# A fused attention and FP4 feed-forward kernel: the first seven slots written out in a new order

### Which function is being tuned?

```python
h = layernorm(x)                                 # x: [8, 128, 256]
q, k, v = h @ Wq, ctx @ Wk, ctx @ Wv             # 16 heads of 128, ctx: [8, 128, 128]
q, k = rmsnorm(q, gq), rmsnorm(k, gk)
x = x + (softmax(q @ k.T / sqrt(128)) @ v) @ Wo
y = layernorm(x)
gate, up, down = fp4_decode(codes) * scales      # 256 -> 2048 -> 256, blocks of 32
x = x + (gelu_tanh(y @ gate.T) * (y @ up.T)) @ down.T
```

### What does the change do?

The loop over slots now starts at slot 7 on every engine, and what the slots before it did is written out call by call, in another order on each engine. The same calls are made in sum. Beside this:

- Keys of tasks 1 and 2 are projected into the two score banks, so the first three key projections wait for no normalisation.
- The ring of turned keys has four places where it had two.
- The splits have a semaphore each, and each step of the layernorm statistics too; loads are issued in another order, all four `wk` pieces early.
- The FP4 scales come chunk by chunk: chunk c is loaded once the exponentials of task 3+3c are done. Before, all were loaded behind the last `m` product.
- The decode of chunk 0 begins in slot 7 (it was 8), and the multiplications of chunks 0 and 1 on POOL in slots 12 and 24 (they were 11 and 23).
- `hidden_high` counts differently. The last `downs` of each half increments `summed` and not `down`; the count that tiles from 29 on wait for is now one lower, and tile 29 waits for `summed`.

```diff
-        k_ring = sb("k_ring", [P, 2, 2, 512], F16)
+        k_ring = sb("k_ring", [P, 4, 2, 512], F16)
...
-        GPSIMD_LOWS = ("wq2", "wq3")
+        GPSIMD_LOWS = ("wk3", "wq2")
...
+        LEAD = 7
+        NK = 4
...
+        def k_bank(t):
+            return S_BANK[t - 1] if t in (1, 2) else K_BANK
...
             sp.wait_ge(m_prod, MG)
-            for i in range(8):
-                sp.dma_start(scale_f[16 * i:16 * i + 16, :],
-                             scales[i:i + 1, :].broadcast_to([16, NF])).then_inc(scales_in, 16)
+            for c in range(CH):
+                sp.wait_ge(exps, 4 + 3 * c)
+                cols = slice(CW * c, CW * c + CW)
+                for i in range(8):
+                    sp.dma_start(scale_f[16 * i:16 * i + 16, cols],
+                                 scales[i:i + 1, cols].broadcast_to([16, CW])).then_inc(scales_in[c], 16)
...
             def keys_high(t):
                 act.wait_ge(k_turned, t + 1)
-                need(act, scores, t - 1)
+                need(act, scores, t - NK + 1)
...
             def hidden_high(u):
                 act.wait_ge(hidden, u + 1)
                 if u < 2:
                     act.wait_ge(mixed, NS - 1 + u)
+                elif u - 2 == last_tile(0):
+                    act.wait_ge(summed, 2)
                 else:
-                    act.wait_ge(down, u - 1)
+                    act.wait_ge(down, u - 1 - (u - 2 > last_tile(0)))
...
             def project_keys(t):
-                need(pe, k_normed, t)
-                need(pe, k_squared, t)
+                if t >= 3:
+                    pe.wait_ge(k_normed, t if t > 3 else 1)
+                    pe.wait_ge(k_squared, t if t > 3 else 1)
...
-            for s in range(FIRST, LAST):
+            project_keys(0)
+            project_keys(1)
+            project_keys(2)
+            ln_turn(0)
+            turn_keys(0)
+            project_keys(3)
+            project_queries(0)
+            m_product(0)
+            m_product(1)
+            turn_keys(1)
+            score(0)
+            sum_queries(0)
+            project_queries(1)
+            project_keys(4)
+            m_product(2)
+            turn_keys(2)
+            m_product(3)
+            project_queries(2)
+            sum_queries(1)
+            turn_keys(3)
+            score(1)
+            m_product(4)
+            m_product(5)
...
+            for s in range(LEAD, LAST):
```

More of the change, by code:

```diff
@@ L149, in xattn_ffn @@
         w_in = {n: sem(f"{n}_in") for n in W_NAMES}
-        gains_in, codes_in, scales_in = sem("gains_in"), sem("codes_in"), sem("scales_in")
+        gains_in, codes_in = sem("gains_in"), sem("codes_in")
+        scales_in = [sem(f"scales{c}_in") for c in range(CH)]
         out_done = sem("out_done")
         const_done, gain_done = sem("const_done"), sem("gain_done")
-        dve_self = sem("dve_self")
         pool_self = sem("pool_self")
-        w_hi = sem("w_hi")
+        hi_done = {n: sem(f"{n}_hi_done") for n in W_NAMES[:-3]}
         lo_done = {n: sem(f"{n}_lo_done") for n in W_NAMES[:-3]}
+        ln_stat, ln_mean = sem("ln_stat"), sem("ln_mean")
         ln_var, ln_rstd, ln_norm = sem("ln_var"), sem("ln_rstd"), sem("ln_norm")
@@ L179, in head_piece, with split_of @@
             return w[..., 512 * g:512 * g + 512]
[L181 to L187, removed]
+        def split_of(name, full, hi, lo, cols, scale):
+            return name, full[..., cols], hi[..., cols], lo[..., cols], scale
+        splits = [split_of("ct_a", ct_f, ct_hi, ct_lo, slice(0, 2 * T), S_C),
+                  split_of("wk0", wk_f, wk_hi, wk_lo, slice(0, 512), S_W),
+                  split_of("wq0", wq_f, wq_hi, wq_lo, slice(0, 512), S_W),
+                  split_of("wk1", wk_f, wk_hi, wk_lo, slice(512, 1024), S_W),
+                  split_of("wq1", wq_f, wq_hi, wq_lo, slice(512, 1024), S_W),
+                  split_of("wk2", wk_f, wk_hi, wk_lo, slice(1024, 1536), S_W),
+                  split_of("wk3", wk_f, wk_hi, wk_lo, slice(1536, 2048), S_W),
+                  split_of("wq2", wq_f, wq_hi, wq_lo, slice(1024, 1536), S_W),
+                  split_of("wq3", wq_f, wq_hi, wq_lo, slice(1536, 2048), S_W),
+                  split_of("cx_a", cx_f, cx_hi, cx_lo, slice(0, 2 * CD), S_C),
+                  split_of("ct_b", ct_f, ct_hi, ct_lo, slice(2 * T, B * T), S_C),
+                  split_of("cx_b", cx_f, cx_hi, cx_lo, slice(2 * CD, B * CD), S_C)]
         order = {piece[0]: n for n, piece in enumerate(splits)}
-        GPSIMD_LOWS = ("wq2", "wq3")
+        GPSIMD_LOWS = ("wk3", "wq2")
         MG = H // 2
-        FIRST, LAST = -3, NS + 4
+        LAST = NS + 4
+        LEAD = 7
+        NK = 4
         def valid(t):
@@ L244, in slot_part @@
         def slot_part(s):
-            for c, base in ((0, 8), (1, 19), (2, 30)):
+            for c, base in ((0, 7), (1, 19), (2, 30)):
                 if base <= s < base + 6:
@@ L251, in slot_weights @@
         def slot_weights(s):
-            for c, base in ((0, 11), (1, 23)):
+            for c, base in ((0, 12), (1, 24)):
                 if base <= s < base + 12:
@@ L282, in load_wq, with load_ct, load_cx, load_x @@
                 load(f"wq{g}", head_piece(wq_f, g), head_piece(wq_v, g))
+            def load_ct(a, b):
+                load("ct_b" if a else "ct_a", ct_f[:, T * a:T * b], ctx_t[:, T * a:T * b])
+            def load_cx(a, b):
+                load("cx_b" if a else "cx_a", part(cx_f[:, CD * a:], (b - a) * CD, (b - a, CD)),
+                     ctx.rearrange("(b t) c -> t b c", t=T)[:, a:b, :])
+            def load_x():
+                sp.dma_start(x_sb[:, 2:B, :], x_v[:, 2:B, :]).then_inc(x_in[1], 16)
+            def load_wv():
+                load("wv", wv_f, wv_t)
             def load_wo(i):
@@ L286, in load_wo @@
                      wo_v[:, 8 * i:8 * i + 8, :])
-            load("ct_a", ct_f[:, 0:2 * T], ctx_t[:, 0:2 * T])
             load_wk(0)
+            load_ct(0, 2)
+            load_wk(1)
+            load_wk(2)
             load_wq(0)
-            load_wk(1)
+            load_wk(3)
             load_wq(1)
-            load_wk(2)
-            load("wv", wv_f, wv_t)
             load_wo(0)
+            load_wv()
             load_wq(2)
-            load_wk(3)
+            load_x()
+            load_cx(0, 2)
+            load_cx(2, B)
             load_wq(3)
-            sp.dma_start(x_sb[:, 2:B, :], x_v[:, 2:B, :]).then_inc(x_in[1], 16)
-            cx_v = ctx.rearrange("(b t) c -> t b c", t=T)
-            load("cx_a", part(cx_f, 2 * CD, (2, CD)), cx_v[:, 0:2, :])
+            load_ct(2, B)
             load_wo(1)
-            load("ct_b", ct_f[:, 2 * T:], ctx_t[:, 2 * T:])
-            load("cx_b", part(cx_f[:, 2 * CD:], (B - 2) * CD, (B - 2, CD)), cx_v[:, 2:B, :])
             for g in range(NG):
@@ L342, in low @@
                 name, src, hi, lo, _ = splits[order[piece]]
-                pool.wait_ge(w_hi, order[piece] + 1)
+                pool.wait_ge(hi_done[name], 1)
                 nc.gpsimd.tensor_tensor(lo, src, hi, ALU.subtract).then_inc(lo_done[name], 1)
@@ L399, in _ @@
             ln_root(0)
-            for s in range(FIRST, LAST):
+            key_root(0)
+            low("wk3")
+            key_root(1)
+            square_low(0)
+            key_root(2)
+            key_root(3)
+            low("wq2")
+            query_root(0)
+            square_low(1)
+            key_root(4)
+            ln_root(1)
+            query_root(1)
+            square_low(2)
+            ln_norm_tile(2)
+            ln_norm_tile(3)
+            normalise_weights(0)
+            query_root(2)
+            normalise_weights(1)
+            key_root(5)
+            square_low(3)
+            ln_root(2)
+            query_root(3)
+            square_low(4)
+            ln_norm_tile(4)
+            key_root(6)
+            normalise_weights(2)
+            query_root(4)
+            normalise_weights(3)
+            square_low(5)
+            ln_norm_tile(5)
+            key_root(7)
+            square_low(6)
+            query_root(5)
+            normalise_weights(4)
+            key_root(8)
+            ln_root(3)
+            ln_norm_tile(6)
+            query_root(6)
+            square_low(7)
+            normalise_weights(5)
+            key_root(9)
+            ln_norm_tile(7)
+            query_root(7)
+            for s in range(LEAD, LAST):
                 if valid(s - 1):
@@ L478, in keys_high @@
                 act.wait_ge(k_turned, t + 1)
-                need(act, scores, t - 1)
-                nc.scalar.activation(k_ring[:, t % 2, 0, :], T_BANK[:, :], ACT.Copy, scale=S_K).then_inc(kt_hi, 1)
+                need(act, scores, t - NK + 1)
+                nc.scalar.activation(k_ring[:, t % NK, 0, :], T_BANK[:, :], ACT.Copy, scale=S_K).then_inc(kt_hi, 1)
             def square_keys(t):
@@ L489, in queries_high @@
                 act.wait_ge(q_proj, t + 1)
+                if t == 0:
+                    act.wait_ge(gain_done, 1)
```

(290 more changed lines are left out.)

75 lines of the change are left out of this document (9 added, 66 removed).

### What does the profiler show before the change?

One profiled execution on the slowest core, in us unless ns is written; L12 is line 12 of the kernel. 1 busy time (PEld: TensorE's weight loads), 2 busy tenths in 40 slices (PEclk: granted clock), 3 DMA queues, 4 the chain that ended last, 5 costly groups with the idle time before them and its releaser, 6 DMA issues.

```text
span 370.8 us, 8364 instructions
## 1 busy us (share of the span) xinstructions
PE 331.3 (89%) x3076; PEld 245.1 (66%) x3076; DVE 272.4 (73%) x576; ACT 231.3 (62%) x559; POOL 222.1 (60%) x226
## 2 busy tenths in 40 slices
PE   1675778699997999999999998899999999999983
PEld 0464657588886888888888875655565665655642
DVE  3676589889997999899999986677369557833323
ACT  4487579579996989999899996423244343332311
POOL 1256589677775988979889786378208615540000
PEclk9999899989999999999999999999999999999999
DMA  7975889300000000000000000000000000000011
GB/s 231 403 272 209 203 100 127 44 3 3 3 2 2 3 2 3 2 1 4 1 4 2 2 2 3 0 3 0 0 2 0 2 0 2 0 2 0 3 57 57
DMA packets 8167, 16.26 MB, mean 44 GB/s; under 512 B 832, under 2 KB 6080, under 8 KB 7744
## 3 DMA queue, kind: packets, MB, share of 16 engines
q1 hardware_dynamic: 7568, 15.47, 16.3%
q10 hardware_dynamic: 560, 0.26, 0.2%
HBM read 14.68 MB, written 1.05 MB: 42 GB/s over the span
## 4 chain that ended last, share of the span: by engine, by line
PE 71%; DVE 10%; issue 8%; ACT 4%; DMA 3%; POOL 3%; SPq 1%; DVEq 0%; ACTq 0%; POOLq 0%
PE bank L878 20%; PE bank L879 20%; PE bank L880 20%; PE bank L928 3%; PE bank L937 3%; DMA stage<-wo 3%; PE bank L901 3%; ACT prob L472 2%; DVE kn L640 1%; DVE m_lo L629 1%; SPq L276 1%; DVE kms L678 1%; DVE bank L647 1%; POOL xn L376 1%; DVE k_ring L683 1%
## 5 line engine op out<-in xcount | busy, mean ns | idle before, releaser
L472 ACT ACTIVATE prob<-bank,neg_top,q_rstd 128x128 f32<-128x128 f32 x128 | 57.0, 469 | 0.4 <-DVE neg_top L652 0.4
L392 POOL TENSOR_TENSOR ffn<-stage,sc_hi 128x512 f16<-128x512 f16 (+1 forms) x30 | 32.0, 1081 | 41.5 <-DVE stage L736 37.6
L365 POOL TENSOR_TENSOR q_rstd<-qms,mhalf 128x4 f32<-128x4 f32 x32 | 34.2, 1069 | 28.0 <-DVE qms L695 27.4
L519 ACT ACTIVATE prob<-bank 128x512 f32<-128x512 f32 x32 | 19.1, 596 | 50.7 <-PE bank L880 50.7
L878 PE MATMUL bank<-xt_hi,ffn 128*128 128x512 f16 x128 | 48.5, 379 | 1.5 <-ACT prob L519 1.5
L880 PE MATMUL bank<-xt_hi,ffn 128*128 128x512 f16 x128 | 48.5, 379 | 0.0
L879 PE MATMUL bank<-xt_lo,ffn 128*128 128x512 f16 x128 | 48.5, 379 | 0.0
L879 PE MATMUL bank<-xt_lo,wq_hi 128*128 128x128 f16 x256 | 45.2, 221 | 2.5 <-issue 2.5
L761 DVE SCALAR_TENSOR_TENSOR bank<-bank,prob 128x512 f32<-128x512 f32 x32 | 22.3, 697 | 32.8 <-ACT prob L519 32.7
L878 PE MATMUL bank<-xt_hi,wq_hi 128*128 128x128 f16 x256 | 45.2, 221 | 0.6 <-DVE q_ring L668 0.6
L880 PE MATMUL bank<-xt_hi,wq_lo 128*128 128x128 f16 x256 | 45.2, 221 | 0.0
(11 more groups left out here) (113 smaller groups left out, 1027.5 us busy)
## 6 DMA issues: line engine op xcount, KB each, us to landing
stage<-packed SPq DMA_DIRECT2D x1, 3072.0 KB, 10.0
stage<-scales SPq DMA_DIRECT2D x8, 384.0 KB, 16.9
stage<-wq SPq DMA_DIRECT2D x4, 512.0 KB, 7.5
stage<-wo SPq DMA_DIRECT2D x2, 1024.0 KB, 10.3
stage<-wk SPq DMA_DIRECT2D x4, 256.0 KB, 6.5
stage<-wv_t SPq DMA_DIRECT2D x1, 1024.0 KB, 8.9
out<-x_sb SPq DMA_DIRECT2D x8, 128.0 KB, 1.8
x_sb<-x SPq DMA_DIRECT2D x1, 768.0 KB, 10.0
```

The costliest lines, as they stand in the source:

```text
L365: nc.gpsimd.tensor_tensor(q_rstd[:, t % 4, :], qms[:, t % 4, :], mhalf[:, 0:HG], ALU.pow).then_inc(q_rstd_done, 1)
L392: ins = nc.gpsimd.tensor_tensor(dst[:, :, k], mags[:, :, k], sc[:, k].unsqueeze(1).broadcast_to([P, 2, b - a]), ALU.mult)
L472: ins = nc.scalar.activation(prob[:, t % 2, h], S_BANK[t % 2][:, h], ACT.Exp, scale=q_rstd[:, t % 4, i:i + 1], bias=neg_top[:, t % 4, i:i ...
L519: nc.scalar.activation(prob[:, u % 2, :], bank[GATE[u % 2]][:, :], ACT.Gelu_apprx_tanh, scale=1.0 / (S_F * S_X)).then_inc(gelued, 1)
```

### How long did it take before?

| | |
|---|---|
| time before, median of 3 (lowest to highest) | 374.31 us (373.79 to 374.78) |
| the profiled execution: its time, its span | 372.74 us, 370.8 us |
| busy in the span: PE, DVE, ACT, POOL | 331.3, 272.4, 231.3, 222.1 us |
| chain that ended last | PE 71%, DVE 10%, issue 8%, ACT 4%, DMA 3%, POOL 3% |

### Faster or slower?

Faster: a run takes 7.3% less time than it did.

The changed kernel takes 346.14 us (median, 345.51 to 347.42) against 374.05 us of the kernel before, timed beside it: a ratio of 0.9273, 95% interval 0.9239 to 0.9308. The profiled span went from 370.8 to 343.8 us, 27.0 us less. I had said 361.0 us, with a range of 355 to 367: the direction was right, the gain is twice what I forecast.

The account below looks back on a forecast made before the run. PE was taken to bound the middle, from 81.89 us, with no engine full before that; 374.3 - 9.5 (start) - 4.0 (end) = 360.8, stated as 361.0 us, range 355.0 to 367.0.

Parts of the forecast that it names:

- PE waits for normalised keys because there is one key bank, and the order puts splits and `m` work ahead: Start, to slot 7: PE waited 13.5 us in eight waits; score banks, deeper ring and new order remove most.
- DVE has its first input at about 4 us and 59 us of work, so slot 7 can't start before about 63 us: Start: a floor of about 63 us on when slot 7 begins, against 81.89 us in the kernel before.
- Four engines that wait in order won't fill completely, I take half of the 19 us: Start: of the 19 us between the 63 us floor and 81.89 us, half is gained, 9.5 us.
- Chunked scales move the same bytes, off this path: Start: loading the scales by chunk moves the same bytes off the path, with no gain counted for it.
- the sum: Whole kernel: 374.3 us less 9.5 at the start and 4.0 at the end, 360.8, stated as 361.0 us.
- PE is busy without a gap from 81.89 us: Middle, from the slot-7 body: PE bounds at 5.74 us a slot, so start gains reach the end one for one.
- The right count gives about 4 us at the end: Last three feed-forward tiles: of PE's three 1.5 us waits the first two go, some tenths stay; about 4 us off.
- The deeper ring: Start: more places for turned keys, with score banks and new order, take away most key waits; no size of its own.

### Why was the prediction right about the direction and wrong about the size?

**Main cause.** The gain is made where the kernel starts, and it is DVE's idle time there. The first softmax weights are turned at 33.93 us and no longer at 44.01, and those of slot 7 at 61.24 us and no longer at 81.75: 20.5 of the 27.0 us of span. From its first input to that point DVE was idle for 18.8 us before (58.82 us busy from 4.15 to 81.75) and is idle for 1.4 us now (54.27 us busy from 5.62 to 61.24). So 17.4 us are idle time filled and 4.5 us less busy time, less 1.5 us because the first input comes later. It takes two things together, keys of three tasks projected ahead into free banks, and calls written in an order that uses them. With the old loops back and the banks kept the kernel took 364.2 us, with the banks taken away and most of the order kept 359.4 us, with both 346.1 us (before 374.05). A one-bank order better than the one tried may lose less. Up to the first turned weights neither gave anything alone: 44.96 us with the banks in the old order, 47.28 us with the new order and one bank, 33.93 us with both. From there to slot 7 the new order takes 27.31 us, with or without the early banks, where the old one takes 34.68 us with the scales by chunk. Most of that is work moved and not work sped up: in this stretch DVE had 73 instructions, 32.2 us busy, in the old order, and has 65, 26.9 us, in the new one, because the others already ran in its idle time ahead of the first turned weights.

**"PE waits for normalised keys because there is one key bank, and the order puts splits and `m` work ahead": right.** The 13.5 us of such waits are 1.7 us in the changed kernel. With one bank in the new order the first four keys go one by one through square, sum, root and normalisation, normalised at 13.1, 19.3, 29.8 and 34.1 us; of the first of these steps, 6.1 us, DVE is busy for 2.3 us.

**"DVE has its first input at about 4 us and 59 us of work, so slot 7 can't start before about 63 us": the first step that failed, worth some 3 us.** I took the busy time of the slow start, 59 us of DVE and 56 us of PE, for a fixed amount of work. It isn't. DVE was busy for 58.82 us with 129 instructions and is for 54.27 us with 128, and although its first input comes 1.5 us later, slot 7 is reached at 61.24 us. Of these 4.5 us, 1.9 lie in ten small instructions (`kms`, 128x4) that took 5.4 us in all before and 3.5 us after, and 0.9 in one large split, `cx_lo`, that is now made behind this point. For the rest I have no row of its own; it would fit that two 128x512 instructions back to back start 0.60 us apart though each lasts 0.68 us, so that one behind a gap counts for more. On PE 545 matmuls are 55.90 us busy before and 50.76 us after, and a part of that is the clock: it was 0.95 in the mean from 44 to 82 us before and is 1.00 in the stretch that answers to it. In the kernel before, the eight f32 matmuls of two `m` products took 3.58 us at 39 us, at a granted clock of 0.52, and 1.89 us at 31 us. The Trainium skill says in "Perfetto Trace Analysis", section "Identifying the Most-Contended Engine", that matmul busy share is not a good measure of the distance to the roofline, because matmuls are pipelined, and to use the busy share of the weight loads and the achieved share of the peak instead. This case does not decide it: over the span PE went from 89% to 95% busy and its weight loads from 66% to 70%, and the 39.5 us in which PE was not busy before are more than the 27.0 us gained.

**"Four engines that wait in order won't fill completely, I take half of the 19 us": the second step that failed, and the main miss, some 8 of the 11 us.** DVE, the one that bounds, did fill: from its first input at 5.6 us to slot 7 at 61.24 us it was busy 54.3 of 55.6 us, 98%. I had no row behind the half. The start gave 20.5 us where I had 9.5.

**"Chunked scales move the same bytes, off this path": wrong.** Before, PE stood for 2.46 us at 70.9 us with no semaphore to wait for, and then worked at the lower clock level (0.50 from 73.34 to 76.5 us); the sum had nothing for it. With the scales alone by chunk that gap is gone and the stretch around it 3.1 us shorter, though the time, 372.7 us, is not clearly below that of before. In the changed kernel the scales in one go cost 7.2 us, 353.3 us, with a gap of 4.9 us. A 16 KB block of the instruction queue was moved there from 56.7 to 58.4 us, where it came from 43.7 to 44.6 us with the scales by chunk, and PE went on 1.5 us after it, as it did in the kernel before (block moved by 71.9 us, PE on at 73.3 us). That the blocks are PE's instructions, and that they wait behind the scale packets on the DMA engines, is my reading; the traces show the late and slow block (1.6 to 1.7 us, against 0.95 us), the full DMA engines (1.00 to 1.07) and the standing PE. The Trainium skill says in "DMA: Bandwidth & Descriptors", section "Queues, rings and completion order", that a DMA engine takes turns between its queues packet by packet. The traces have scale packets that took up to 3.4 us in the kernel before, against some 0.2 us by chunk, so a turn is long. One such turn does not account for a block that comes 13 us late, and no trace shows what it waited for; that part stays open.

**"PE is busy without a gap from 81.89 us": wrong by one gap.** In slot 11 POOL's first multiplication of the decode waited for a join of signs and magnitudes that DVE does in slot 12, and PE then waited 2.4 us for POOL's low part of the squared queries. The change starts the decode one slot earlier and the multiplication one slot later. Slots 10 to 12 went from 19.97 to 17.42 us, and the wait is also gone with the old loops back and the new slot numbers kept. No run changed these numbers alone.

**"The right count gives about 4 us at the end": right.** The last stretch is 4.6 us shorter, and with the old count back the kernel took 351.2 us, 5.0 us more (4.3 by the ratios), with the same three gaps of 1.5 us. I had expected some tenths of one gap to stay; 0.2 us did.

**The deeper ring** that I counted among the causes gives nothing in this order: with two places the kernel took 346.4 us.

**The sum.** Forecast 9.5 + 4.0 = 13.5 us. Measured in the span: 10.1 + 7.4 + 3.1 at the start (keys and order, order, scales), less 0.7 in slots 7 to 9, where DVE is now full, plus 2.6 and 4.6, makes 27.1 us, 27.0 but for rounding. The parts are not independent: undone one at a time, order, banks, scales and count cost 18.1, 13.3, 7.2 and 5.0 us, 43.6 us in sum, far more than the 27.9 us that all bring together.

### What carries over to other kernels?

When no engine of a pipeline is more than about three quarters busy in its fill phase and each waits in program order, don't discount a hand-placed order by a flat half. Find the busiest engine (here DVE, 76%), the serial chain that it waits on, and what buffer cuts that chain (here two idle PSUM banks), and ask whether the calls are placed so that others run meanwhile; up to the first softmax weights either alone brought nothing here. A row in which an engine waits for "issue" beside or just behind full DMA engines is a price of its own, and it was larger in the faster kernel: here a bulk transfer that nobody needed soon was better cut in pieces and spread. And busy time read in a slow phase can hold low clock and long instructions: a floor made of it was too high here, by 4.5 us in 59 on DVE.

### What did the runs show of the hardware that I had not expected?

With the 3 MB of scales loaded in eight transfers PE stopped with all semaphores met: for 2.5 us in the kernel before, for 4.9 us in the changed kernel with its scales in one go, and not at all with the scales by chunk. After each such stop the granted clock was at its lower level, 1.2 GHz (0.50 from 73.34 to 76.5 us, and from 59.87 to 65 us), which is a second price of the same gap. The eight transfers kept the DMA engines full at only 131 to 141 GB/s from 50 to 58 us of that last run, where the weights came at 395 GB/s from 10 to 20 us of the changed kernel.
